# Two turns instead of three between a unit's first products and its Y products

**Trace summary.** One profiled execution on the slowest core, in us unless ns is written; L12 is line 12 of the kernel. 1 busy time (PEld: TensorE's weight loads), 2 busy tenths in 40 slices (PEclk: granted clock), 3 DMA queues, 4 the chain that ended last, 5 costly groups with the idle time before them and its releaser, 6 DMA issues.

```text
span 304.9 us, 8476 instructions; the slowest of 8 cores (304.3 to 304.9 us)
## 1 busy us (share of the span) xinstructions
PE 264.4 (87%) x2481; PEld 236.3 (78%) x2481; DVE 215.6 (71%) x569; ACT 170.6 (56%) x363; POOL 178.9 (59%) x143
## 2 busy tenths in 40 slices
PE   0066789789999999999999999996879999999990
PEld 0065689778989898988888998984769899999960
DVE  4998568889898998989898989898563232233224
ACT  2150467775767676666767676765154455444331
POOL 0789729156565647474746565664602978888710
PEclk9999999999999999999999999999999999999997
DMA  6893037979669667496596455455104866300001
GB/s 130 203 333 122 2 115 147 279 227 185 197 195 169 198 180 199 114 192 186 169 196 185 145 149 166 135 180 152 58 0 124 218 205 189 98 0 3 0 1 70
DMA packets 10253, 44.33 MB, mean 145 GB/s; under 512 B 1760, under 2 KB 2656, under 8 KB 10208
## 3 DMA queue, kind: packets, MB, share of 16 engines
q1 hardware_dynamic: 10208, 43.79, 53.7%
HBM read 43.19 MB, written 0.59 MB: 144 GB/s over the span
## 4 chain that ended last, share of the span: by engine, by line
PE 70%; DVE 15%; issue 7%; ACT 3%; POOL 2%; DMA 1%; DVEq 1%; ACTq 0%; POOLq 0%
PE bank L205 41%; PE bank L1067 21%; PE bank L1117 3%; DVE bank L268 2%; PE bank L1073 2%; DVE cv L706 1%; POOL wlo L887 1%; DVE wolo L652 1%; DVE Z L714 1%; PE bank L1015 1%; DMA tok_par<-in_tokpar 1%; DVE tok_T L273 1%; DVE tok_T L267 1%; ACT acc L260 1%; DVE acc L853 0%
## 5 line engine op out<-in xcount | busy, mean ns | idle before, releaser
L887 POOL TENSOR_TENSOR wlo<-stage,whi 128x1024 fp32r<-128x1024 f32 x49 | 122.8, 2509 | 2.0 <-ACT whi L341 2.0
L205 PE MATMUL bank<-hhi,whi 128*128 128x268 f32 (+1 forms) x260 | 77.6, 299 | 0.4 <-POOL wlo L887 0.3
L205 PE MATMUL bank<-hhi,wlo 128*128 128x268 f32 (+1 forms) x260 | 74.2, 285 | 0.0
L205 PE MATMUL bank<-hlo,whi 128*128 128x268 f32 (+1 forms) x260 | 74.0, 284 | 0.0
L1067 PE MATMUL bank<-wohi,ys 128*128 128x512 f32 x192 | 71.1, 412 | 1.4 <-DVE wolo L654 0.6
L932 POOL TENSOR_TENSOR M<-Z,G 128x256 f32<-128x256 f32 x32 | 23.9, 747 | 68.9 <-DVE Z L714 66.6
L341 ACT ACTIVATE whi<-stage 128x1024 fp32r<-128x1024 f32 x49 | 51.8, 1058 | 12.0 <-DMA stage<-in_w_mix 7.6
L706 DVE SCALAR_TENSOR_TENSOR cv<-bank,par,cv 128x256 f32<-128x256 f32 x96 | 46.4, 484 | 12.2 <-ACT cv L446 3.3
L205 PEld LDWEIGHTS bank<-hhi,whi 128*128 128x128 f32 x260 | 48.9, 188 | 6.2 <-issue 5.2
L205 PEld LDWEIGHTS bank<-hlo,whi 128*128 128x128 f32 x260 | 49.0, 189 | 0.1
L205 PEld LDWEIGHTS bank<-hhi,wlo 128*128 128x128 f32 x260 | 48.8, 188 | 0.0
(11 more groups left out here) (179 smaller groups left out, 482.7 us busy)
## 6 DMA issues: line engine op xcount, KB each, us to landing
stage<-in_w_mix SPq DMA_DIRECT2D x32, 768.0 KB, 5.7
stage<-in_w_ffn SPq DMA_DIRECT2D x16, 768.0 KB, 4.8
DEC<-decay SPq DMA_DIRECT2D x16, 256.0 KB, 7.1
stage<-in_w_bc SPq DMA_DIRECT2D x1, 512.0 KB, 5.7
out<-acc SPq DMA_DIRECT2D x2, 256.0 KB, 2.4
tok_x<-in_x SPq DMA_DIRECT2D x1, 136.0 KB, 2.3
par<-in_par SPq DMA_DIRECT2D x1, 128.0 KB, 5.6
w_dt<-in_w_dt SPq DMA_DIRECT2D x1, 128.0 KB, 8.1
```

What stands on the lines that cost most here:

```text
L205: mm = nc.tensor.matmul(outs, wx[i % WSLOTS][:, wcol], hx(k), start=(k == 0 and nth == 0), stop=(k == KE - 1 and nth == 2))
L887: tt(wlo[i % WSLOTS][:], stage[i % STAGES][:, 0:2 * E], whi[i % WSLOTS][:].bitcast(F32), ALU.subtract).then_inc(wt["lo"], 1)
```

**Timings so far.**

- time, median of 3 runs: 306.27 us (306.02 to 307.44)
- the profiled execution: 306.39 us, span 304.9 us
- span of each core: 304.3 to 304.9 us
- granted TensorE clock: 0.987 to 0.995 of full speed
- TensorE busy (PE): 264.4 us, 87% of the span
- VectorE busy (DVE): 215.6 us, 71%
- GpSimd busy (POOL): 178.9 us, 59%
- ScalarE busy (ACT): 170.6 us, 56%
- chain that ended last, by engine: PE 70%, DVE 15%, issue 7%, ACT 3%

**Computes.**

```python
proj = input_states @ W_in.T                 # 512 -> gate 4096, hidden 4096, B, C, dt
h_BC = silu(causal_conv4(h_BC, conv_w, conv_b))
dt = softplus(dt + dt_bias);  At = -exp(A_log) * dt
M = (C @ B.T) * exp(segsum(At))              # within a chunk of 64 tokens
Yd = M @ (hidden * dt)
Yoff = (C @ states) * exp(A_cum)
y = Yd + Yoff + D * hidden
yf = y * silu(gate)
yn = norm_w * yf * rsqrt(mean(yf * yf) + EPS)
h = layernorm(h + yn @ W_out.T)
h = layernorm(h + (silu(h @ w_gate.T) * (h @ w_up.T)) @ w_down.T)
```

**Modification.** One constant, from which the number of turns, the rings and the late units follow.

```diff
--- before.py
+++ after.py
@@ -61,7 +61,7 @@
 ENTRIES = 1 + NJ + NM
 STAGES = 7
 WSLOTS = 3
-LAG = 3
+LAG = 2
 OSLOTS = LAG + 4
 RING = LAG + 2
 EARLY = STAGES + 1
```

**After the run.** New time over old: 1.0047, so close to no change.

| | before | after |
|---|---|---|
| time, median of 8 runs | 306.10 us | 307.72 us |
| ratio after / before | | 1.0047, 95% interval 1.0035 to 1.0059 |
| span of the slowest core in the profile | 304.9 us | 306.3 us |
| granted TensorE clock, by core | 0.987 to 0.995 | 0.973 to 0.994 |

The kernel is slower by about 1.45 us. The experiments ran on two other chips, where the MLP (behind 226 us) ran at a lower granted clock than here (0.84 on most cores of the first, 0.93 to 0.96 on the second, 1.00 here), so times there are told as ratios to the kernel before on the same chip, and stages of the mixer by their times from the start. The ratios leave out executions in which the cores of one die ran several us longer at a lower clock than the others.

The account below looks back on a forecast made before the run. The prediction took TensorE, busy without a gap in the middle of the mixer, as the bound there. +2.8 us at the start and -3.75 us at the end gave about -1 us, 306.3 to 305.3 us, range 303.8 to 307.0.

Parts of the forecast that it names:

- +2.8 us at the start of the mixer: Start of the mixer: hidden 5 starts 2.8 us later than before, 2.3 us of it work moved in from the end.
- -3.75 us at its end: After the last gate: 3.0 us from the dropped turn and 0.75 us from the squares' ended wait, together -3.75 us.
- the old distance of 3.0 us: End of the mixer: Y products of one late unit to the next's, 3.0 us, about 2.3 us being products now done earlier.
- GpSimd's sum of squares comes ahead of a low part of weights: End of the mixer: with one late unit fewer, the last squares' 0.75 us wait for GpSimd's sum goes.
- The middle of the mixer: Middle of the loop: TensorE busy 50.00 of 50 us, so one turn stays at roughly 5.2 us.
- TensorE's wait for G: Start of the mixer: unit 0's transposes need the bank DVE copies G from until 53.28, so TensorE waits about 1.7 us.
- The strongest way to the slower side: Turns 3 to 5: DVE and late low parts of weights each time cost TensorE 1 us; 308.5 us, chance of slower 0.10.
- the low part of weights: Start of the mixer: weight entry 5's low part, behind GpSimd's M of unit 1, may hold hidden 4 half a microsecond.

**Why the prediction was wrong.**

The forecast was 305.3 us, 1 us faster, as the sum of +2.8 us at the start of the mixer and -3.75 us at its end. Measured was 307.7 us, 1.45 us slower, outside the range of 303.8 to 307.0.

**The main cause.** The step that failed is the -3.75 us forecast for the way from the last gate products to the MLP behind the mixer. On cores at full clock this way got only 0.85 us shorter (22.51 to 21.66 us), on the core whose clock stayed low longest 0.06 us (22.48 to 22.42). Two things lengthened it that the forecast had not counted: TensorE waited for the last unit's scan, and VectorE (DVE) was held in the norm behind a GpSimd operation. They hide one another. With both removed (the start values of the last scan written a turn earlier, GpSimd's operation started behind the norm's reciprocals) the two-turn kernel took 0.9972 of the time of the kernel before (0.9961 to 0.9982), with both still in it 1.0044 on the same chip. The 2.2 us between the two are most of the miss of 2.4 us.

**First, the last scan's start values (a term left out).** The "late" units are the last of the mixer's 32, which run when no hidden and gate products are left; each has its scan, its Y products and its output products. The forecast took the old distance of 3.0 us between two of them as what a dropped turn gives back; the distances changed, and the dropped turn gave 1.9 us. With three turns ScalarE had written the start values of a late scan one turn ahead of the scan (the last ones at 208.25 us for a scan at 210.40); with two, writing and scan are in the same turn, and ScalarE first loads a table (1.28 us) and converts two weight tiles (1.06 and 0.63 us). DVE stood 1.35 us, TensorE 0.53 and 0.36 us behind it. Writing the last unit's start values a turn earlier brought the kernel from 1.0044 to 1.0006, about 1.2 us. With that the stretch from the first late turn to the last output product is 9.56 us on a core at full clock; it had been 13.31 in the kernel before. So the forecast -3.75 us is then met up to that point, and in the changed kernel the same stretch gave 2.56 us.

**Second, DVE held behind GpSimd (not foreseen).** The forecast welcomed that GpSimd's sum of squares comes ahead of a low part of weights. TensorE's wait of 0.75 us for it did go, and the way from the last Y products to the last output product fell from 5.71 to 5.13 us. The forecast didn't follow the low parts that then moved later: two of them, 4.68 us in one piece, now lay over `rms_sum`, a pair of DVE instructions on one column each in the norm. Before, GpSimd's operation ended at 218.07 and `rms_sum` began at 218.12. The first of the pair, 0.2 us alone, ends when GpSimd does. On a core at full clock the way from the last output product to the MLP's first grew from 9.20 to 10.91 us by it, 1.7 us. Moving this one GpSimd operation over `rms_sum` in the kernel before cost 0.41% (0.29 to 0.53), 1.3 us, by itself. The same thing stood in the trace of before: at 48.29 us DVE's low part of an output weight (`wolo`) took 2.90 us where its like takes 0.74, with GpSimd busy to 50.63. Behind it on DVE stands the copy of G that TensorE waits for at the start of the mixer; the forecast took that copy as late as it was and didn't ask what made it late.

The Trainium skill, "SBUF — State Buffer", section "Who interferes with whom", says that a DVE instruction with two inputs in SBUF contends with a GpSimd instruction that reads SBUF, that the port pair they share is an exclusive lock, and that the order of issue decides which of the two blocks. The traces agree: `rms_sum` and `wolo` have two such inputs and were held 1.6 to 2.2 us; the reciprocals with one input took 0.26 us for two at the same time, as before, and the convolution's taps, whose first input lies in PSUM, took 0.48 us each with GpSimd busy or not.

**Third, TensorE's clock (not foreseen).** At the start of the mixer TensorE waited 2.0 us for DVE's copy of G (the product of B and C, a factor of M). After that gap the granted clock was at 0.5 (1.2 GHz) for some 3 to 4 us on five of eight cores, while in the kernel before no core fell there. With DVE's held instruction moved away and the gap at 0.42 us, none fell. The fall put 0.2 to 0.7 us on the start of four of the five. In the late units three of eight cores stayed at 0.5 for 6 to 10 us, and their last output products ended 1.6 to 2.6 us later than before, those of cores at full clock there and at the start 0.5 to 0.6 us earlier. That is why the two effects hide one another: a core whose clock is low reaches the norm after GpSimd is done and isn't held, a core at full clock is held. Keeping GpSimd off the norm alone therefore gained nothing (1.0048 against 1.0044), while on its cores at full clock the MLP began 1.7 us earlier. With the start values early, no core had the long low stretch in two profiles, and the same edit then was worth 1.05 us. The long low stretch doesn't need the fall at the start: with the gap at 0.42 us and no fall there, five of eight cores had it late. What makes it last on one core and not on its neighbour stays open.

In the Trainium skill, "TensorE: Matmul & The Clock Gate", Part 1, the engine's clock is half rate by default and activity releases it, with 1.2 and 2.4 GHz as the two states of the gate. The windows of the mixer agree: 1.00 or 0.50, and values between only where a window spans a change.

**What was right.** The middle of the mixer didn't change: TensorE busy 50.00 of 50 us, one turn 5.16 us in both. TensorE's wait for G was forecast as 1.7 us and was 2.0. The strongest way to the slower side that I named, weights and DVE keeping TensorE waiting by 1 us in each of turns 3 to 5, didn't happen: the only waits there were 0.3 to 0.7 us for M, GpSimd's factor of the Y products, and 0.3 us for a low part of weights. Rings as long as before didn't bring the time back (1.0079), so the time isn't lost to them.

**What was luck.** The start was forecast 2.8 us longer. On cores at full clock it was 2.0 us longer: a second wait for M, 0.8 us at 62.6 us, went as well, which the forecast had not counted, and the low part of weights held TensorE 0.3 us, not half a microsecond. The slowest core came out at 2.76 us, but through the low clock, which was no part of the forecast. So it is also in part luck that the repaired kernel (-0.9 us) lands at the forecast's -1: its way from the last gate products to the MLP was 3.7 us shorter on seven of eight cores, but its start took 2.0 us more rather than 2.8 where the clock stayed full. By the profiles its last core began the MLP 1.2 us earlier than the last one of the kernel before (226.58 and 227.78 us, on two chips); why the whole time fell by 0.9 only is not shown.

**What to carry to other kernels.**

When a pipeline loses a stage, look for producers and consumers that had been a turn apart and now share one, above all in the last turns, where the producing engine has a table load or other once-only work in front. An engine that moves later or earlier also moves against instructions that it never synchronises with: here a 0.2 us instruction in a serial chain was held 1.7 us by a GpSimd operation with time to spare. A repair that shows nothing alone may be hidden behind a second cause of the same length on other cores; try both before dropping either.

**What the runs showed of the hardware that I had not expected.**

- A gap of 2.0 us in TensorE's work, after a long stretch with none, was followed by a clock of 0.5 on 5, 3, 6, 2, 6, 4 and 4 of eight cores in seven profiles with it, and on none in the three profiles without it. Equal programs with equal gaps fall on some cores and not on others.
- The low clock lasted 3 to 4 us where TensorE then had dense work, and 6 to 10 us on some cores in the late units of the changed kernel, where gaps of 0.4 to 0.7 us lay between products. With two of these gaps (0.53 and 0.36 us) removed no core had the long form in two profiles. That these gaps feed it is argued, not shown: in the late units of the kernel before, with gaps of 0.3 to 0.7 us, it lasted 3 to 4 us.
- The price of a hold depends on where GpSimd's operations lie: in the kernel with early start values `rms_sum` took 2.04 us on a core at full clock and 1.16 us on one whose clock had been low and which came later.
